# Inverse root and bias addition moved on GpSimd, squares one iteration ahead, one values' product in the next slot, and new PSUM banks

## The chip, the cores and the metric

The kernel runs on one core of a Trainium2 chip. The metric is the time of one execution in microseconds, as the median of several runs. The engines are TensorE (PE, with its weight loads PEld), VectorE (DVE), ScalarE (ACT), GpSimd (POOL) and SyncE (SP), which issues the transfers.

## What is computed

Two layers on 16 sequences of 256 tokens with 256 features. The first is an RMS norm with a scale and shift for each sequence, which come from a quantised projection of a condition; the second is a transformer block with adaptive layer norms, rotary attention over 16 heads and a feed-forward part.

```python
# layer 0 (x: 16 x 256 x 256)
scale, shift = split(quantised(c) @ quantised(w_proj) + b_proj)
x = x * rsqrt(mean(x * x) + 1e-6) * rms_weight * (1 + scale) + shift
# layer 1
h = ada_norm(x, cond, ...)                       # layer norm, then a scale and shift by sequence
q, k, v = heads(h @ wq + bq), heads(h @ wk + bk), heads(h @ wv + bv)
q, k = rotary(q), rotary(k)
out = softmax(q @ k.T / sqrt(16)) @ v
x = x + out @ wo + bo
x = x + gelu(ada_norm(x, cond, ...) @ ff_w1 + ff_b1) @ ff_w2 + ff_b2
```

## The kernel before

The tokens stay in SBUF in a tile `X` from the load to the last layer. A batch is one sequence. The attention part is a pipeline over `b` from -3 to 15 (`pipeline`): iteration `b` does the attention of batch `b`, the maxima of batch `s = b + 1`, the projections of `f = b + 2` and the first norm of `l = b + 3`; iterations 4 to 11 are a loop on the chip, two at a time. Each engine has its own `iteration`, and the order of the calls in it is the order of its queue. A function `live` leaves out batches that don't exist. The feed-forward part follows in a second pipeline (`feed_forward`) that the change doesn't touch.

TensorE's iteration has eight slots, `attend(0)` to `attend(7)`. A slot has four score products (`scores`, into `s2`, which ScalarE's `exp` reads) and four for the maxima of the next batch (`scores_for_max`, into `s1`, which VectorE's `maxima` reduces). `scores` of slot p waits for the exponential of slot p - 1, `scores_for_max` for the maximum of slot p - 1. Between the slots stand four products of values with probabilities (`mix`, into `po`), the transposes that stack keys and queries (`stack`, into the banks `mb`), the projections, the output product (`project_out`) and the transposes of the normalised input (`x_t`).

The fourth `mix` of a batch is issued in the next iteration, in slot 0. ScalarE copies its result (`mix_out`, line 585), SyncE sends the four groups to DRAM and the sums of the exponentials to a tile `sums` (`put_mixed`, lines 321 and 324), VectorE takes their reciprocals (`invert`, line 837), and SyncE and GpSimd bring them together with the values (`get_mixed`, `put_rsum`, `get_rsum`, `scale_mixed`).

The first norm of batch `l`: ScalarE squares and sums `X` (line 664), GpSimd makes the inverse root (`inverse_rms`, lines 420 and 423), VectorE scales `X` by it and by a row that TensorE selects (line 865) and adds another (line 870). Then VectorE takes the statistics, GpSimd the second inverse root (line 504), and VectorE normalises into `xh` (line 911). ScalarE applies the affine (line 710) after the transposes, VectorE and GpSimd split the result for the projection (lines 853 and 433), and `add_bo` (line 441) adds the output bias to `X`.

Three PSUM banks `mb` are shared by sixteen uses an iteration. The table `USES` gives for each use its bank, the batch that it serves (relative to `b`) and the semaphore that tells that it is free again; `bank_free` makes TensorE wait for the use before it of the same bank.

Of the kernel before, what the change touches and what calls it, by code (L numbers as in the profile page):

```python
# [29 lines left out]
ACT = mybir.ActivationFunctionType  # L30
# [36 lines left out]
def build(nc, x_in, cond, cond_t, mask, wproj_t, rows48, vecs, bias_row, rope, ident_in,  # L67
          wqkv_in, wo_in, ada1_in, ada2_in, w1_in, w2_in, out):
    with ExitStack() as ctx:
# [178 lines left out]
        def by(s, per, n):  # L248
            return lambda batch: (s, batch * per + n)

        USES = [(0, 1, by(stk_ready[1], 4, 1)), (1, 1, by(stk_ready[1], 4, 2)),
                (2, 1, by(stk_ready[1], 4, 3)), (0, 1, by(stk_ready[1], 4, 4)),
                (1, 0, by(mrow_ready, 2, 2)), (2, 3, by(x1_ready, 1, 1)),
                (0, 2, by(rotated, 2, 1)), (1, 2, by(rotated, 2, 2)),
                (2, 1, by(mrow_ready, 2, 1)),
                (0, 1, by(v_ready, 1, 1)),
                (1, 2, by(stk_ready[0], 4, 1)), (2, 2, by(stk_ready[0], 4, 2)),
                (0, 2, by(stk_ready[0], 4, 3)), (1, 2, by(stk_ready[0], 4, 4)),
                (2, -2, by(x2_ready, 1, 1)), (1, 3, by(h_f, 1, 1))]
# [22 lines left out]
        def _(sp):  # L282
# [65 lines left out]
            def iteration(b, par, hb):  # L348
                put_mixed(b - 1, 1 - par, 1)
# [5 lines left out]
                if live(b) and live(b + 4):  # L355
                    wait(sp, x_loaded[par], (hb + 2) * 16)
                    load_x(b + 4, par)
# [26 lines left out]
        def _(pool):  # L384
# [29 lines left out]
            def iteration(b, par, hb):  # L414
# [13 lines left out]
                if first(b):  # L428
                    inverse_rms()
# [13 lines left out]
                early = isinstance(b, int) and b < 0  # L443
                if not early:
                    add_bo()
# [3 lines left out]
                if not first(b):  # L449
                    inverse_rms()  # L450
# [54 lines left out]
                if early:  # L505
                    add_bo()
# [60 lines left out]
        def _(act):  # L567
# [19 lines left out]
            def stack(n, par, u, t):  # L587

                if live(n):
                    for h in range(2):  # L590
# [25 lines left out]
            def maxima_row(n, u):  # L616
                if live(n):
                    wait(act, mt_done, 2 * n + u + 1)
                    wait(act, max_in[u], 32 * n)
                    nc.scalar.copy(mrow[32 * u:32 * u + 8, :], bank((U_MT0, U_MT1)[u])[32 * u:32 * u + 8, 0:SEQ]).then_inc(mrow_ready, 1)  # L620

# [29 lines left out]
            def iteration(b, par, hb):  # L651
# [3 lines left out]
                exp(b, 0)  # L655
                mix_out(b - 1, 1 - par, 3)
                stack(s, 1 - par, 1, 0)
                exp(b, 1)
                stack(s, 1 - par, 1, 1)
                if live(l):  # L660
                    wait(act, x_loaded[1 - par], (hb + 2 + par) * 16)
# [631 lines left out]
```

## Time and profile before

| | before |
|---|---|
| median of 3 runs | 618.12 us (618.04 to 618.26) |
| the profiled execution: time | 619.01 us |
| its span, first to last instruction | 617.2 us |
| TensorE busy | 553.4 us (90%) |
| VectorE busy | 402.1 us (65%) |
| ScalarE busy | 375.2 us (61%) |
| GpSimd busy | 361.1 us (59%) |
| main loop, one batch | 21.56 us |

A busy engine's time counts every moment in which an instruction of it ran. A timeline lists instructions in order of time, neighbours of one kind merged; what an engine waited before a row stands in brackets, with the instruction that ended the wait. The span is 1.8 us shorter than the time of the same execution.

### The profile page before, as it was taken

To read this page: it belongs to the slowest core of one execution; us is meant where nothing else is said; L and a number is where in the kernel's file an instruction comes from. 1 tells how busy PE (TensorE), PEld (TensorE's weight loads), DVE (VectorE), ACT (ScalarE), POOL (GpSimd) and SP (SyncE) were. 2 spreads that over 40 slices of the span, in tenths; PEclk is the share of its full clock that TensorE was granted. 3 is DMA by queue.
4 is the path that set the end of the run, shared out by engine and by line. 5 is a ranking of instruction groups with operands and counts; after the bars stand their busy time and mean duration, and the time that the engine had idled before them with its cause. 6 is when DMAs were issued, how large, how long until landed. Compare 5 with 4: busy or idle time off the path is not lost.

```text
span 617.2 us, 15256 instructions
## 1 busy us (share of the span) xinstructions
PE 553.4 (90%) x5469; PEld 452.8 (73%) x5469; DVE 402.1 (65%) x684; ACT 375.2 (61%) x698; POOL 361.1 (59%) x451
## 2 busy tenths in 40 slices
PE   4458899899999999999999998786999999999997
PEld 4236666676677667667766765466999999999997
DVE  6566787788778778777877865524434565665541
ACT  5133677888897888889788877543343343333331
POOL 3363655557555755755575562326777777767764
PEclk9985699999999999999999998876999999999999
DMA  8300011122112112211211211111000000000011
GB/s 272 122 1 1 3 37 54 56 82 79 53 59 72 58 48 80 78 48 58 71 53 54 72 56 43 48 55 53 19 18 19 35 17 17 22 29 17 17 36 35
DMA packets 34894, 31.55 MB, mean 51 GB/s; under 512 B 7266, under 2 KB 33522, under 8 KB 34852
## 3 DMA queue, kind: packets, MB, share of 16 engines
q1 hardware_dynamic: 34852, 30.99, 15.5%
q8 instruction: 26, 0.43, 0.3%
q14 instruction: 16, 0.13, 0.1%
HBM read 17.61 MB, written 12.85 MB: 49 GB/s over the span
## 4 chain that ended last, share of the span: by engine, by line
PE 75%; ACT 7%; DVE 6%; issue 6%; POOL 4%; DMA 1%; SPq 0%; DVEq 0%; ACTq 0%; POOLq 0%
PE mb L984 32%; PE s L984 25%; PE po L984 10%; ACT prob L573 4%; PE mb L1073 3%; ACT stk L596 2%; PE mb L1083 2%; DVE nmax L817 2%; POOL qk L457 1%; PE mb L1138 1%; DMA prob<-in_ada 1%; DVE rot L828 1%; PE mb L1187 1%; DVE rot L826 1%; POOL tok L494 1%
## 5 line engine op out<-in xcount | busy, mean ns | idle before, releaser
L817 DVE TENSOR_REDUCE nmax<-s 128x4 f32<-128x1024 f32 x128 | 156.0, 1219 | 43.8 <-PE s L984 43.7
L573 ACT ACTIVATE prob<-s 128x1024 f32<-128x1024 f32 x128 | 132.5, 1035 | 26.7 <-PE s L984 26.2
L984 PE MATMUL s<-stk 64*128 64x256 f32 x1024 | 107.3, 319 | 15.7 <-ACT prob L573 12.0
L984 PE MATMUL s<-hT,tok 128*128 128x256 f32 x768 | 106.9, 290 | 3.2 <-ACT qk L639 3.2
L984 PEld LDWEIGHTS s<-stk 64*128 64x128 f32 x1024 | 74.6, 194 | 43.5 <-issue 16.0
L984 PE MATMUL mb<-w,stk 128*128 128x256 f32 x768 | 101.9, 282 | 2.1 <-POOL stk L534 2.1
L984 PEld LDWEIGHTS s<-hT,tok 128*128 128x128 f32 x768 | 99.3, 196 | 4.4 <-issue 4.4
L984 PEld LDWEIGHTS mb<-w,stk 128*128 128x128 f32 x768 | 96.2, 190 | 2.6 <-POOL stk L534 2.6
L984 PE MATMUL mb<-wqkv,hT 128*128 128x512 f32 (+1 forms) x384 | 80.2, 351 | 0.0
L596 ACT CAST stk<-mb 128x512 fp32r<-128x512 f32 x128 | 69.2, 597 | 17.4 <-PE mb L1073 16.6
L984 PE MATMUL po<-prob,val 128*32 128x256 f32 x1024 | 70.7, 395 | 0.0
L984 PEld LDWEIGHTS mb<-wqkv,hT 128*128 128x128 f32 x384 | 60.0, 192 | 9.2 <-issue 0.4
L639 ACT ACTIVATE qk<-s,vec 128x256 f32<-128x256 f32 x64 | 26.8, 473 | 63.8 <-PE s L984 63.8
L433 POOL TENSOR_TENSOR hT<-hf,hT 128x512 fp32r<-128x512 f32 x16 | 20.4, 1277 | 75.8 <-DVE hT L853 75.8
L457 POOL TENSOR_TENSOR qk<-rot 128x512 f32<-128x512 f32 x32 | 43.1, 1346 | 36.2 <-DVE rot L828 36.2
L950 DVE CAST stk<-rot 128x512 fp32r<-128x512 f32 x32 | 35.1, 1100 | 37.1 <-ACT rot L639 37.1
L534 POOL TENSOR_TENSOR stk<-qk,stk 128x512 fp32r<-128x512 f32 x32 | 41.5, 1299 | 27.1 <-DVE stk L950 27.1
L639 ACT ACTIVATE rot<-s,vec 128x256 f32<-128x256 f32 x64 | 26.8, 475 | 36.2 <-PE s L984 36.2
L534 POOL TENSOR_TENSOR stk<-rot,stk 128x512 fp32r<-128x512 f32 x32 | 41.4, 1295 | 11.3 <-DVE stk L950 11.3
L1073 PE MATMUL mb<-ident,tok 64*128 64x64 f32 x896 | 44.9, 239 | 0.0
L984 PEld LDWEIGHTS po<-prob,val 128*32 128x32 f32 x1024 | 27.1, 111 | 20.6 <-issue 1.9
L605 ACT CAST tok<-qk 128x512 fp32r<-128x512 f32 x32 | 19.8, 620 | 34.2 <-POOL qk L457 33.6
(137 smaller groups left out, 821.1 us busy)
## 6 DMA issues: line engine op xcount, KB each, us to landing
mixed<-oT SPq DMA_DIRECT2D x32, 256.0 KB, 2.2
X<-in_x SPq DMA_DIRECT2D x16, 256.0 KB, 3.5
on<-mixed SPq DMA_DIRECT2D x32, 128.0 KB
rbc<-rsums SPq DMA_DIRECT2D x32, 128.0 KB
out<-rot SPq DMA_DIRECT2D x16, 256.0 KB, 2.1
prob<-in_ada SPq DMA_DIRECT2D x2, 512.0 KB, 5.8
oT<-in_w SPq DMA_DIRECT2D x1, 1024.0 KB, 9.3
w_raw<-in_w SPq DMA_DIRECT2D x1, 1024.0 KB, 7.3
```

The lines of the kernel that those rows point to most:

```text
L433: g.tensor_tensor(hT[:, par, 1], hf[:], hT[:, par, 0].bitcast(F32), ALU.subtract).then_inc(hT_ready, 1)
L457: g.tensor_tensor(qk[:, t, :], rot[:, t, 0, :], rot[:, t, 1, :], ALU.add).then_inc(summed, 1)
L534: g.tensor_tensor(g_l[:, par, m, :], g_f[i], g_h[:, par, m, :].bitcast(F32), ALU.subtract).then_inc(g_ready, 1)
L573: nc.scalar.activation(prob[:, (p // 2) % 2, 2 * (p % 2):2 * (p % 2) + 2].rearrange("p j t n -> p (j t n)"), s2[:].rearrange("p j t n -> p ...
L596: nc.scalar.copy(stk[:, :, par, 4 * u:4 * u + 4, c:c + STK], src).then_inc(stk_ready[u], 1)
L605: nc.scalar.copy(slots[:, 0, :, 1:3, :], src[:, 0].to_broadcast([P, NH, 2, HD]))
L639: a = nc.scalar.activation(g_f[i][:, u, :], ff_bank(m), ACT.Gelu, bias=vec[:, V_F1 + m:V_F1 + m + 1])
L817: v.tensor_reduce(dst[:, 8 * u:8 * u + 2, :, i:i + 1], s1[:], AX.X, ALU.max, negate=True).then_inc(maxed, 1)
L950: v.tensor_copy(g_h[:, par, 2 * i:2 * i + 2, :], g_f[i]).then_inc(g_hi, 1)
L984: return nc.tensor.matmul(o, lhs, rhs, start=start, stop=stop, skip_group_check=True)
L1073: a = nc.tensor.transpose(bank(halves[h])[:, c:c + STK], src[r, 4 * u + i, :].bitcast(F32), ident[r, r])
L1083: a = nc.tensor.transpose(bank(k)[:, t * P:(t + 1) * P], nmax[:, u, t, :], ident[:])
```

## The change

On GpSimd `inverse_rms` stands first in every iteration, ahead of the lower part of the projection's input, and `add_bo` last (before, from batch 0 on, the addition stood behind that lower part and the inverse root behind `scale_mixed`). On ScalarE the squares of a batch are issued one iteration earlier, behind `mix_out(b, par, 0)`, and the copy of the fourth `mix` and the casts of the stacks in front of it are ordered anew. On TensorE the fourth `mix` stands in slot 1. On SyncE the load of `X` stands first. The table `USES` has new banks.

```diff
-        USES = [(0, 1, by(stk_ready[1], 4, 1)), (1, 1, by(stk_ready[1], 4, 2)),
...
+        USES = [(0, 1, by(stk_ready[1], 4, 1)), (2, 1, by(stk_ready[1], 4, 2)),
...
             def iteration(b, par, hb):
+                if live(b) and live(b + 4):
+                    wait(sp, x_loaded[par], (hb + 2) * 16)
+                    load_x(b + 4, par)
                 put_mixed(b - 1, 1 - par, 1)
...
-                if live(b) and live(b + 4):
-                    wait(sp, x_loaded[par], (hb + 2) * 16)
-                    load_x(b + 4, par)
...
-                if first(b):
-                    inverse_rms()
+                inverse_rms()
                 if live(f):
...
-                early = isinstance(b, int) and b < 0
-                if not early:
-                    add_bo()
                 if last(b):
                     rstd2(0)
                 scale_mixed(b - 2)
-                if not first(b):
-                    inverse_rms()
...
-                if early:
-                    add_bo()
+                add_bo()
...
-            def stack(n, par, u, t):
+            def stack(n, par, u, t, half=None):
...
-                    for h in range(2):
+                    for h in range(2) if half is None else (half,):
...
+            def square(n, loaded, count):
+
+                if live(n):
+                    wait(act, loaded, count)
+                    wait(act, rin_ready, n)
+                    for t in range(NT):
+                        q = nc.scalar.activation(sq_junk[:, t, :], X[:, bass.ds(n * NT + t, 1), :].rearrange("p o n -> p (o n)"),
+                                                 ACT.Square, scale=1.0 / float(np.sqrt(D)), accum_out=ss[:, t:t + 1])
+                    q.then_inc(squared, 1)
...
                 exp(b, 0)
+                stack(s, 1 - par, 1, 0, 0)
+                exp(b, 1)
+                stack(s, 1 - par, 1, 0, 1)
                 mix_out(b - 1, 1 - par, 3)
-                stack(s, 1 - par, 1, 0)
-                exp(b, 1)
                 stack(s, 1 - par, 1, 1)
...
                 exp(b, 3)
                 mix_out(b, par, 0)
+                square(b + 4, x_loaded[par], (hb + 3) * 16)
                 hi(f, 0)
...
-                residual(b - 2)
+                residual(b - 2, mb[2] if last(b) else None)
...
-                    if p == 0:
+                    if p == 1:
                         mix(b - 1, odd, 3)
-                    elif p % 2 == 0:
+                    elif p and p % 2 == 0:
                         mix(b, par, p // 2 - 1)
...
-                project_out(b, b - 2)
+                project_out(b, b - 2, mb[2] if last(b) else None)
```

ScalarE's queue at the start of an iteration in the loop, before. L710 is the affine, L573 an exponential, L585 the copy of a values' product, L596 the cast of a stack, L664 the squares.

```order
L710 ACTIVATE hf<-mb,aff 128x256 x2
L573 ACTIVATE prob<-s 128x1024
L585 COPY oT<-po 128x256
L596 CAST stk<-mb 128x2x4x64 x2
L573 ACTIVATE prob<-s 128x1024
L596 CAST stk<-mb 128x2x4x64 x2
L664 ACTIVATE sq_junk,ss<-X 128x256 x2
L573 ACTIVATE prob<-s 128x1024
L620 CAST mrow<-mb 8x256
```

The same place after the change, from the exponential behind the affine on; the line numbers are those of the changed file (exponential L566, copy L578, cast L589, squares L621).

```order
L566 ACTIVATE prob<-s 128x1024
L589 CAST stk<-mb 128x2x4x64
L566 ACTIVATE prob<-s 128x1024
L589 CAST stk<-mb 128x2x4x64
L578 COPY oT<-po 128x256
L589 CAST stk<-mb 128x2x4x64 x2
L566 ACTIVATE prob<-s 128x1024
L613 CAST mrow<-mb 8x256
L607 CAST onT<-onf 128x512
L566 ACTIVATE prob<-s 128x1024
L578 COPY oT<-po 128x256
L621 ACTIVATE sq_junk,ss<-X 128x256 x2
```

The copy of the fourth values' product stands behind exponential 1 and two single casts, no more behind exponential 0, and the squares stand behind the copy of slot 3.

TensorE's queue from the second half of slot 0 to the stacks behind slot 1, before. The rows with `po` are the fourth values' product, those with `tok` the stacks, those with `s` the score products and the products for the maxima.

```order
L984 MATMUL s<-stk 128x256 [waits maxed,stk_ready0]
L984 MATMUL s<-stk 128x256 x3
L984 MATMUL po<-prob,val 32x256 [waits ot_ready,exped]
L984 MATMUL po<-prob,val 32x256 x7
L984 MATMUL mb<-ident_r,tok 128x64 [waits h_f,stk_ready0]
L984 MATMUL mb<-ident_r,tok 128x64
L1073 MATMUL mb<-ident,tok 128x64 x14
L984 MATMUL s<-stk 128x256 [waits exped]
L984 MATMUL s<-stk 128x256 x3
L984 MATMUL s<-stk 128x256 [waits maxed]
L984 MATMUL s<-stk 128x256 x3
L984 MATMUL mb<-ident_r,tok 128x64 [waits stk_ready1,stk_ready0]
```

And after.

```order
L984 MATMUL mb<-ident_r,tok 128x64 [waits stk_ready0]
L984 MATMUL mb<-ident_r,tok 128x64
L1073 MATMUL mb<-ident,tok 128x64 x14
L984 MATMUL s<-stk 128x256 [waits exped]
L984 MATMUL s<-stk 128x256 x3
L984 MATMUL s<-stk 128x256 [waits maxed]
L984 MATMUL s<-stk 128x256 x3
L984 MATMUL po<-prob,val 32x256 [waits ot_ready,exped]
L984 MATMUL po<-prob,val 32x256 x7
L984 MATMUL mb<-ident_r,tok 128x64 [waits stk_ready1,h_f]
```

The values' product has gone from the front of the first stacks to behind slot 1, and the wait for the affine (`h_f`) from the first stacks to the second.

GpSimd's queue from the end of one iteration into the next, before (L433 the lower part, L441 the bias addition, L406 the scaling of the mixed values, L420 and L423 the inverse root).

```order
L501 TENSOR_TENSOR var<-mv,eps_ln 128x2 [waits mv_ready]
L504 TENSOR_TENSOR rstd<-var,neg_half 128x2 [waits xh_ready,rstd_s]
L427 CAST sel_b<-vec 128x128 [waits ab_done]
L433 TENSOR_TENSOR hT<-hf,hT 128x512 [waits h_hi]
L441 TENSOR_TENSOR X<-X,bias_sb 128x512 [waits xh_ready]
L406 TENSOR_TENSOR onf<-on,rbc 128x512 [waits rsum_in,ont_ready,mix_in1,mix_in0]
L420 TENSOR_TENSOR ss<-ss,eps_rms 128x2 [waits squared]
L423 TENSOR_TENSOR rin<-ss,neg_half 128x2 [waits scaled,rin_s]
```

And after (L432 the lower part, L440 the bias addition).

```order
L495 TENSOR_TENSOR var<-mv,eps_ln 128x2 [waits mv_ready]
L498 TENSOR_TENSOR rstd<-var,neg_half 128x2 [waits xh_ready,rstd_s]
L440 TENSOR_TENSOR X<-X,bias_sb 128x512 [waits xh_ready]
L427 CAST sel_b<-vec 128x128 [waits ab_done]
L420 TENSOR_TENSOR ss<-ss,eps_rms 128x2 [waits squared]
L423 TENSOR_TENSOR rin<-ss,neg_half 128x2 [waits scaled,rin_s]
L432 TENSOR_TENSOR hT<-hf,hT 128x512 [waits h_hi]
L406 TENSOR_TENSOR onf<-on,rbc 128x512 [waits rsum_in,ont_ready,mix_in1,mix_in0]
```

The bias addition follows the root of the layer norm directly, and the inverse root of the first norm has moved in front of the lower part.

## Rows read from the trace of the kernel before

**Rows 1.** The page: busy time of each engine, and TensorE's clock in 40 slices.

```profile
PE 553.4 (90%) x5469; PEld 452.8 (73%) x5469; DVE 402.1 (65%) x684; ACT 375.2 (61%) x698; POOL 361.1 (59%) x451
...
PEclk9985699999999999999999998876999999999999
```

**Rows 2.** Timeline of TensorE: start, us, instruction [idle before it].

```profile
51.66 0.42 PE L984 MATMUL mb<-ident_r,tok 64*128 64x64 f32 x2 [0.48 <-ACT hf L710]
...
264.70 0.74 PE L984 MATMUL s<-stk 64*128 64x256 f32 x8
265.37 1.07 PE L984 MATMUL po<-prob,val 128*32 128x256 f32 x16
...
269.24 0.74 PE L984 MATMUL s<-stk 64*128 64x256 f32 x8 [0.55 <-ACT prob L573]
...
273.13 0.74 PE L984 MATMUL s<-stk 64*128 64x256 f32 x8
...
275.62 1.03 PE L984 MATMUL s<-stk 64*128 64x256 f32 x8
```

**Rows 3.** Timeline of ScalarE in the same iteration.

```profile
264.96 1.02 ACT L710 ACTIVATE hf<-mb,aff 128x256 f32<-128x256 f32 x2 [0.46 <-PE mb L1138]
265.87 1.02 ACT L573 ACTIVATE prob<-s 128x1024 f32<-128x1024 f32 x1
266.77 0.38 ACT L585 COPY oT<-po 128x256 f32<-128x256 f32 x1
267.18 1.07 ACT L596 CAST stk<-mb 128x512 fp32r<-128x512 f32 x2
268.14 1.04 ACT L573 ACTIVATE prob<-s 128x1024 f32<-128x1024 f32 x1
...
270.00 0.46 ACT L664 ACTIVATE sq_junk<-X 128x256 f32 x1
...
273.68 1.03 ACT L573 ACTIVATE prob<-s 128x1024 f32<-128x1024 f32 x1 [0.77 <-PE s L984]
...
276.36 0.62 ACT L605 CAST tok<-qk 128x512 fp32r<-128x512 f32 x1 [1.39 <-POOL qk L457]
...
286.52 1.02 ACT L710 ACTIVATE hf<-mb,aff 128x256 f32<-128x256 f32 x2 [0.46 <-PE mb L1138]
```

**Rows 4.** Timeline of VectorE.

```profile
262.08 0.73 DVE L911 TENSOR_SCALAR xh<-X,mv,rstd 128x256 f32 x2
262.76 1.23 DVE L817 TENSOR_REDUCE nmax<-s 128x4 f32<-128x1024 f32 x1
...
271.17 0.34 DVE L837 RECIPROCAL rsum<-sums 128x32 f32<-128x32 f32 x1
272.17 0.87 DVE L865 SCALAR_TENSOR_TENSOR X<-X,rin,mb 128x256 f32 x2 [0.66 <-POOL rin L423]
...
274.87 1.21 DVE L817 TENSOR_REDUCE nmax<-s 128x4 f32<-128x1024 f32 x1
```

**Rows 5.** Timeline of GpSimd.

```profile
267.12 1.28 POOL L433 TENSOR_TENSOR hT<-hf,hT 128x512 fp32r<-128x512 f32 x1 [4.84 <-DVE hT L853]
```

**Rows 6.** Timeline of SyncE's issues.

```profile
267.18 0.36 SPq L321 DMA_DIRECT2D mixed<-oT  x1
```

**Rows 7.** Timeline of the last iteration and behind it: issue, and reciprocal that waits.

```profile
393.88 0.36 SPq L321 DMA_DIRECT2D mixed<-oT  x1
...
397.52 0.35 DVE L837 RECIPROCAL rsum<-sums 128x32 f32<-128x32 f32 x1 [1.05 <-DMA sums<-oT]
...
415.79 0.36 SPq L321 DMA_DIRECT2D mixed<-oT  x1
...
418.43 0.35 DVE L837 RECIPROCAL rsum<-sums 128x32 f32<-128x32 f32 x1 [2.47 <-DMA sums<-oT]
```

**Rows 8.** Timeline before batch 0, GpSimd and VectorE.

```profile
68.37 1.28 POOL L441 TENSOR_TENSOR X<-X,bias_sb 128x512 f32<-128x512 f32 x1
68.52 1.60 DVE L911 TENSOR_SCALAR xh<-X,mv,rstd 128x256 f32<-128x256 f32 x2
```

More of the change, by code:

```diff
@@ L249, in by @@
             return lambda batch: (s, batch * per + n)
-        USES = [(0, 1, by(stk_ready[1], 4, 1)), (1, 1, by(stk_ready[1], 4, 2)),
[L252 to L259, printed above, removed]
+        USES = [(0, 1, by(stk_ready[1], 4, 1)), (2, 1, by(stk_ready[1], 4, 2)),
+                (1, 1, by(stk_ready[1], 4, 3)), (0, 1, by(stk_ready[1], 4, 4)),
+                (2, 0, by(mrow_ready, 2, 2)), (1, 3, by(x1_ready, 1, 1)),
+                (0, 2, by(rotated, 2, 1)), (2, 2, by(rotated, 2, 2)),
+                (0, 1, by(mrow_ready, 2, 1)),
+                (1, 1, by(v_ready, 1, 1)),
+                (2, 2, by(stk_ready[0], 4, 1)), (0, 2, by(stk_ready[0], 4, 2)),
+                (1, 2, by(stk_ready[0], 4, 3)), (2, 2, by(stk_ready[0], 4, 4)),
+                (0, -2, by(x2_ready, 1, 1)), (1, 3, by(h_f, 1, 1))]
         (U_STK1, U_MT1, U_AB, U_QK, U_MT0, U_V, U_STK0, U_WO, U_XT) = (
@@ L655, in iteration @@
                 exp(b, 0)
+                stack(s, 1 - par, 1, 0, 0)
+                exp(b, 1)
+                stack(s, 1 - par, 1, 0, 1)
                 mix_out(b - 1, 1 - par, 3)
-                stack(s, 1 - par, 1, 0)
-                exp(b, 1)
                 stack(s, 1 - par, 1, 1)
-                if live(l):
-                    wait(act, x_loaded[1 - par], (hb + 2 + par) * 16)
-                    wait(act, rin_ready, l)
-                    for t in range(NT):
-                        q = nc.scalar.activation(sq_junk[:, t, :], X[:, bass.ds(l * NT + t, 1), :].rearrange("p o n -> p (o n)"),
-                                                 ACT.Square, scale=1.0 / float(np.sqrt(D)), accum_out=ss[:, t:t + 1])
-                    q.then_inc(squared, 1)
+                if first(b):
+                    square(0, x_loaded[0], 16)
                 if first(b):
```

## The prediction

> **What bounds the kernel now.** The reading starts on the page: TensorE is busy 90% of the span and no other engine more than 65%, and the granted clock is at 9 tenths or more in nearly all of the main loop [rows 1]. So a gain has to come out of TensorE's gaps, and those have to be found inside one batch, since the loop repeats. I took the timeline of TensorE for the iteration that starts at 264.70 us, and count from there (t = 0 is the first score product, slot 0). The affine on ScalarE goes from 264.96 to 286.52 in the next iteration: a period of 21.56 [rows 3].
>
> Inside the period TensorE shows gaps at four places [rows 2]. Slot 2 (269.24, t = 4.54) waited 0.55 for ScalarE's exponential 1. In slot 4 (275.62) eight products take 1.03 instead of the 0.74 of a slot without a wait: 0.29 of waiting, and VectorE's maximum before it (274.87) ends just then [rows 4]. The stacks ahead of slot 6 wait for GpSimd's lower parts, and slot 6 waits for a maximum again. The gap before slot 2 belongs to ScalarE, the three others to a chain that starts in VectorE: reciprocal 271.17, then 0.66 of idleness until GpSimd's inverse root is there, the scaling of x at 272.17 (t = 7.47), the addition to it, rotation, maximum [rows 4]. Whoever moves that scaling moves slot 4, GpSimd's sums, the stacks and slot 6 by about as much, unless another of their inputs becomes the later one.
>
> **The change, part by part, in one iteration.**
>
> *Inverse root first, squares one iteration ahead.* The root of a batch then stands at the front of GpSimd's long idle time (4.84 us before 267.12 [rows 5]) and ends no wait any more: the 0.66 are free to go. That is the gain that the change can have. On ScalarE the squares (two of 0.46 with their readouts, 270.00 [rows 3]; 0.92 with nothing overlapped) now lie behind exponential 3 and the copy of slot 3. There ScalarE waits for GpSimd's sum anyway: 1.39 before the cast at 276.36 [rows 3]. Cost nothing; with that cover gone, 0.92.
>
> *What is late next.* Without the root VectorE could start the scaling behind the reciprocal. But the reciprocal waits for a transfer that carries the sums of the exponentials, and this transfer hangs on the fourth product of values with probabilities, which the change moves from slot 0 to slot 1. So that chain has to be walked.
>
> *Values' product in slot 1.* Before, this product stood at 265.37 (t = 0.67), its copy on ScalarE started at 266.77 (t = 2.07) and SyncE issued the transfer at 267.18, 0.41 later [rows 2, 3, 6]. Now:
> – Slot 1 waits for exponential 0, which starts at t = 1.17 behind the affine of t = 0.26 [rows 3]. From an exponential's start to the scores that wait for it is 1.10 (268.14 to 269.24 [rows 2, 3]): slot 1 at t = 2.27. TensorE has one product less in front of it and arrives earlier, for nothing.
> – Slot 1's products take 0.67 (264.70 to 265.37 [rows 2]), the values' product some 1.0 and the stacks 0.6 (the timeline's next starts): t = 2.94, 3.94, and slot 2 at 4.54, where it is now. The 0.55 in front of slot 2 are gone and stand before slot 1. Gain nothing.
> – ScalarE: exponential 1 starts 0.55 behind slot 1 (273.13 to 273.68 [rows 2, 3]), t = 2.82, and holds ScalarE for 0.90 (265.87 to 266.77). Then one cast, 0.48 (half of 267.18 to 268.14): 4.20. The values' product is over at 3.94, so ScalarE is the later one. Copy at 4.20, issue on SyncE at 4.61.
> – The transfer: where VectorE waited for it, the reciprocal started 2.64 after the issue in one case (415.79 to 418.43) and 3.64 in another (393.88 to 397.52) [rows 7]. I take 2.64, because the DMA's share, read in tenths of a microsecond, shows the packets of this transfer ending as soon behind the issue in the loop as in that case; 3.64 stays for the range. Reciprocal at t = 7.25, against 6.47 now.
> – The reciprocal lasts 0.34, and VectorE starts the next operation some 0.05 to 0.09 before the end of one (262.08 plus 0.73 is 262.81, the next stands at 262.76 [rows 4]): scaling at t = 7.52, against 7.47 now.
> The root's wait is replaced by the transfer's. Sum for one iteration: +0.05, on 12 iterations (batches 1 to 12 have both the reciprocal and the scaling) +0.6, with bounds of -3.6 and +12 (rivals 1 and 2).
>
> *Bias addition last.* Its time leaves GpSimd's stretch in front of the scaling of the mixed values and enters, with the root, the idle 4.84 [rows 5]: room enough. But VectorE normalises x just then. In the first iterations the addition already stands there: beside GpSimd's addition at 68.37, which takes 1.28, VectorE's two normalisations from 68.52 take 1.60 instead of 0.73 [rows 4, 8]. So they should now take 0.87 more in every iteration. What hides it: the transposes that need them come after the output product, 1.9 behind their start (264.70 less the 0.5 of the transposes, 264.2), so the normalised x at 263.7 is in time by 0.5; the maximum behind it moves from 262.76 to 263.6 and ends near 264.85, and slot 0 needs it half a slot in, at 265.03: in time by 0.2; the residual behind that frees a bank before t = 1, and TensorE waits for exponential 0 until 2.27 anyway. Cost nothing from batch 2 on; in batches 0 and 1, which have no output product to cover it, 0.1 each: +0.2. With the cover gone altogether it would be 0.87 an iteration.
> The Trainium skill, SBUF — State Buffer, section "SBUF: two separate sides", says that VectorE and GpSimd share one port pair under an exclusive lock, so that the loser waits for the winner's whole instruction. It speaks against this change; the trace agrees with the 1.60 against 0.73 above.
>
> *New banks.* The stacks of slot 0 wait no more for ScalarE's affine but for the residual and an old cast. In the loop this lies in front of slot 1 and is hidden. Before batch 0 it was a wait of 0.48 at 51.66 [rows 2]. Part of what is won there falls into slices with a half clock (5 and 6 in the clock's row [rows 1]), whose end need not move along: -0.5, between -1.0 and +1.0. In the last iteration and after it nothing on the path moves.
>
> *The load of x* stands first on SyncE now. It is issued some ten microseconds before its squares need it, and is over when the sums go out: nothing.
>
> **Sum.** +0.6 (loop) + 0.2 (batches 0 and 1) - 0.5 (start) = +0.3 us. The profiled execution has a span of 617.2 and a time of 619.01; the changed one would then have 617.5 and 619.3. Against the median of the runs, 618.12, that is 618.4.
>
> **The rivals.**
> 1. *The chain to the transfer is shorter than walked*, and VectorE scales behind the reciprocal with nothing awaited. Then the 0.29 in slot 4 go and with them all that follows moves up by as much: 12 x 0.3 = 3.6, with the start 3.9: 614.2. For it: all of the 0.66 is plain idleness. Against it: the walk puts the reciprocal 0.8 later, and each step has a row.
> 2. *The transfer takes longer: slower than before.* The wait on the sums is in VectorE's own order, with scaling, rotation and maxima behind it and TensorE's slot 4 behind these. It decides from 2.7 us on between issue and reciprocal; every 0.1 beyond is 1.2 us in all. At 3.64 [rows 7] it is 12 x 1.0: 630.4; at half of that, 624. For it: one of two cases. Against it: in that case other packets ran in between, and the loop has none there.
> 3. *The shared ports are exposed*: the same mechanism as above, with a cover that fails. All of it is 13 x 0.87 = 11, 629.7; by the row at 68.52 this is what the rule of the SBUF page comes to. The thinnest cover is the 0.2 us at slot 0; missed by 0.2 an iteration it is 2.6: 621.
> 4. *The clock at the start.* The slices at half clock end with the beginning of batch 0. An estimate from the clock's row: two slices of 15.4 us near half speed, and if a tenth to a fifth of that time moves to the other level, 3 us either way.
>
> **How the numbers follow.** Forecast (one wait takes the place of the other): 0.40, its own range 617.0 to 620.0. Rival 1, in full or half: 0.30. Rival 2: 0.17. Rival 3: 0.06. Rival 4: 0.07, half to each side. A measurement of this kernel can tell about 0.2% (1.24 us) from no change. Faster: 0.30 + 0.03 = 0.33. Slower: 0.17 + 0.06 + 0.04 = 0.27. Same: 0.40. The range takes in rival 1 whole and the others up to half: 613.5 to 623.0.
>
> **What would show it.** In the changed kernel VectorE's reciprocal should stand behind idleness of about 0.8 that ends with the sums' transfer, the scaling right behind it at t = 7.5, and no idleness should end with the root. Slot 1 should wait for exponential 0, slot 2 for nothing. The normalisation should take 1.6 in every iteration, and the period should be within 0.1 of 21.56. If the scaling stands at 7.2 or before, rival 1 is right; if later than 7.6, rival 2; if transposes or slot 0 wait for VectorE, rival 3. The prediction is wrong if the period moves by more than 0.1 us.

## The result and the profile after

The changed kernel takes 616.37 us (median of 17 runs, 615.37 to 618.98), the kernel before in the same comparison 618.27 (17 runs, 616.76 to 620.5). The ratio is 0.9972, with a 95% interval of 0.9959 to 0.9985: faster by 0.28%, where the forecast was "no change that can be told" at 618.4. The time lies inside the range; the direction was missed. The profiled execution has a time of 616.8 us and a span of 615.0 (before 619.01 and 617.2).

The page of the changed kernel, TensorE's busy time and the granted clock over 40 slices:

```profile
PE 551.0 (90%) x5469; PEld 450.6 (73%) x5469; DVE 414.2 (67%) x684; ACT 377.2 (61%) x698; POOL 362.3 (59%) x451
PEclk9985799999999999999999998977999999999999
```

Against [rows 1] VectorE is busy 12.1 us longer and TensorE 2.4 us shorter, with as many products.

One iteration of the loop, from its timelines. TensorE (start us, us, engine, line, operation, tiles, shape; in brackets the wait before it and what ended it); t counts from the first row:

```profile
263.85 0.75 PE L984 MATMUL s<-stk 64*128 64x256 f32 x8
...
266.17 0.74 PE L984 MATMUL s<-stk 64*128 64x256 f32 x8 [0.61 <-ACT prob L566]
266.84 1.07 PE L984 MATMUL po<-prob,val 128*32 128x256 f32 x16
268.43 0.71 PE L984 MATMUL s<-stk 64*128 64x256 f32 x8
...
275.65 0.50 PE L984 MATMUL s<-stk 64*128 64x256 f32 x4 [0.37 <-DVE nmax L817]
```

ScalarE in the same iteration:

```profile
264.18 1.02 ACT L710 ACTIVATE hf<-mb,aff 128x256 f32<-128x256 f32 x2 [0.54 <-PE mb L1138]
265.10 1.02 ACT L566 ACTIVATE prob<-s 128x1024 f32<-128x1024 f32 x1
...
268.10 0.39 ACT L578 COPY oT<-po 128x256 f32<-128x256 f32 x1
```

SyncE: the issue of the transfer in a written-out iteration (batch 1), then in the loop:

```profile
95.38 0.38 SPq L321 DMA_DIRECT2D mixed<-oT  x1
...
268.52 0.36 SPq L321 DMA_DIRECT2D mixed<-oT  x1
268.94 1.13 SPq L324 DMA_DIRECT2D sums<-oT  x2
```

VectorE, the same two iterations:

```profile
98.03 0.35 DVE L837 RECIPROCAL rsum<-sums 128x32 f32<-128x32 f32 x1 [0.62 <-DMA sums<-oT]
...
261.23 1.69 DVE L911 TENSOR_SCALAR xh<-X,mv,rstd 128x256 f32 x2
...
271.37 0.35 DVE L837 RECIPROCAL rsum<-sums 128x32 f32<-128x32 f32 x1 [0.96 <-DMA sums<-oT]
271.67 0.87 DVE L865 SCALAR_TENSOR_TENSOR X<-X,rin,mb 128x256 f32 x2
```

GpSimd beside VectorE's normalisation:

```profile
261.15 1.28 POOL L440 TENSOR_TENSOR X<-X,bias_sb 128x512 f32 x1
```

The waits of the whole kernel, summed (in all, times, longest):

```profile
DVE rsum L837 <- DMA sums<-oT: 16.0, 16, 2.5
```

The picture is the one that was walked, but for one size. Slot 1 waits 0.61 for the exponential (t = 2.32; forecast 2.27), slot 2 waits for nothing, the copy is at t = 4.25 (4.20) and the issue at 4.67 (4.61). VectorE waits for the sums sixteen times, where it did so twice before, and no longer for GpSimd's root (10.7 us in 14 waits before). The normalisation takes 1.69, because the bias addition runs beside it. What differs is the transfer's step: the reciprocal starts 2.65 behind the issue in the written-out iteration (95.38 to 98.03), as forecast, but 2.85 in the loop (268.52 to 271.37). So the scaling stands at t = 7.82 in this iteration, not 7.52, and slot 4 still waits, 0.37 where it waited 0.29.

The time by stages. A batch counts from the affine at the start of its iteration to the next one's; the last stage before the feed-forward part is that of batches 13 to 15. The 21.56 us a batch of the kernel before is one of two values that alternate in its loop, 21.56 and 21.65; the mean over the eight batches is 21.63:

| stage | before, us | after, us | difference |
|---|---|---|---|
| to the affine at the start of batch 0's iteration | 71.33 | 70.38 | -0.95 |
| four written-out batches | 85.40 | 84.33 | -1.07 |
| eight batches in the loop | 173.00 (21.63 each) | 174.99 (21.87 each) | +1.99 |
| one written-out batch | 21.27 | 21.32 | +0.05 |
| the last ones, to the feed-forward part | 96.90 | 94.63 | -2.27 |
| feed-forward part | 169.30 | 169.35 | +0.05 |

At 351 us, the start of batch 13, the two kernels stand within 0.02 us of each other, and the whole gain comes behind it. The busy time of each engine in the last stage (from:to and length, then busy time and instructions of PE, PEld, DVE, ACT and POOL, granted clock, DMA share, GB/s), of the kernel before:

```profile
351.00:447.90 96.90, 81.82 (x777) 64.38 (x777) 46.65 (x75) 55.66 (x94) 47.14 (x48) 0.88 0.14 46
```

and of the changed one:

```profile
351.00:445.70 94.70, 79.92 (x777) 62.73 (x778) 47.07 (x76) 55.91 (x94) 47.06 (x48) 0.91 0.15 47
```

TensorE runs the same 777 products in 1.9 us less of busy time in it, at a mean granted clock of 0.91 instead of 0.88. It is idle for 15.1 us of the stage before and for 14.8 after, so that nearly all of the gain is in the products themselves. The timeline shows where. Before:

```profile
391.91 0.50 PE L984 MATMUL s<-stk 64*128 64x256 f32 x4
392.34 1.07 PE L984 MATMUL po<-prob,val 128*32 128x256 f32 x16
393.53 0.50 PE L984 MATMUL s<-stk 64*128 64x256 f32 x4
396.52 0.66 PE L1187 MATMUL s<-ident,xh 128*128 128x128 f32 x4 [2.49 <-DVE xh L940]
397.11 0.50 PE L984 MATMUL s<-stk 64*128 64x256 f32 x4
397.54 1.44 PE L984 MATMUL po<-prob,val 128*32 128x256 f32 x16
```

After:

```profile
391.38 0.50 PE L984 MATMUL s<-stk 64*128 64x256 f32 x4
393.00 0.50 PE L984 MATMUL s<-stk 64*128 64x256 f32 x4 [1.12 <-ACT prob L566]
393.43 1.07 PE L984 MATMUL po<-prob,val 128*32 128x256 f32 x16
396.00 0.66 PE L1187 MATMUL s<-ident,xh 128*128 128x128 f32 x4 [1.49 <-DVE xh L940]
...
397.01 1.07 PE L984 MATMUL po<-prob,val 128*32 128x256 f32 x16
...
401.60 0.80 PE L984 MATMUL s<-stk 64*128 64x256 f32 x4 [2.72 <-ACT prob L566]
402.33 1.93 PE L984 MATMUL po<-prob,val 128*32 128x256 f32 x16
```

Before the change the values' product of the last iteration stands in slot 0, and TensorE then idles 2.49 us until VectorE's normalised x is there. With the product in slot 1 TensorE idles about as long in all, but in two pieces: 1.12 in front of slot 1, until exponential 0 is there, and 1.49 behind the product. From slot 0's products to the transposes it is 4.61 us before (391.91 to 396.52) and 4.62 after (391.38 to 396.00). What differs is the granted clock. Before, it falls at 398.1 to the lower of its two levels, 1.2 GHz: the values' product at 397.54 takes 1.44, the one at 403.48 1.93 instead of 1.07, until 408.4. After the change the values' product at 397.01 still takes 1.07, and the clock falls only at 401.0, in the gap of 2.72 us, until 407.8. That is a gain in a place in which the prediction said that nothing moves.

### The profile page after: what moved, and what is told of

Read it like the earlier page. It is cut to its first block, busy times and chain, and to the rows that moved or that the text cites. A ratio compares the mean times of both kernels' runs of the same rounds, so it can differ in the third digit from the quotient of the medians.

```text
span 615.0 us, 15235 instructions
## 1 busy us (share of the span) xinstructions
PE 551.0 (90%) x5469; PEld 450.6 (73%) x5469; DVE 414.2 (67%) x684; ACT 377.2 (61%) x698; POOL 362.3 (59%) x451
## 4 chain that ended last, share of the span: by engine, by line
PE 64%; DVE 10%; issue 8%; ACT 6%; POOL 5%; DMA 3%; SPq 2%; DVEq 0%; ACTq 0%; POOLq 0%
PE mb L984 28%; PE s L984 23%; PE po L984 7%; DVE nmax L817 3%; ACT prob L566 3%; DMA sums<-oT 2%; PE mb L1073 2%; POOL qk L451 2%; DVE rot L826 1%; DVE rot L828 1%; PE mb L1138 1%; PE mb L1083 1%; ACT hf L710 1%; DVE xh L911 1%; PE mb L1187 1%
## 5 line engine op out<-in xcount | busy, mean ns | idle before, releaser
L566 ACT ACTIVATE prob<-s 128x1024 f32<-128x1024 f32 x128 | 132.0, 1031 | 33.1 <-PE s L984 31.0
L589 ACT CAST stk<-mb 128x512 fp32r<-128x512 f32 x128 | 70.3, 591 | 17.0 <-PE mb L1073 16.5
L432 POOL TENSOR_TENSOR hT<-hf,hT 128x512 fp32r<-128x512 f32 x16 | 20.5, 1283 | 44.4 <-DVE hT L853 44.4
L984 PEld LDWEIGHTS po<-prob,val 128*32 128x32 f32 x1024 | 27.1, 110 | 20.4 <-issue 1.5
L412 POOL TENSOR_TENSOR onT<-onf,onT 128x512 fp32r<-128x512 f32 x16 | 20.9, 1308 | 34.0 <-ACT onT L607 34.0
```

Source lines behind the costliest of these rows:

```text
L412: g.tensor_tensor(onT[:, 1], onf[:], onT[:, 0].bitcast(F32), ALU.subtract).then_inc(ont_ready, 1)
L432: g.tensor_tensor(hT[:, par, 1], hf[:], hT[:, par, 0].bitcast(F32), ALU.subtract).then_inc(hT_ready, 1)
L566: nc.scalar.activation(prob[:, (p // 2) % 2, 2 * (p % 2):2 * (p % 2) + 2].rearrange("p j t n -> p (j t n)"), s2[:].rearrange("p j t n -> p ...
L589: nc.scalar.copy(stk[:, :, par, 4 * u:4 * u + 4, c:c + STK], src).then_inc(stk_ready[u], 1)
L984: return nc.tensor.matmul(o, lhs, rhs, start=start, stop=stop, skip_group_check=True)
```

## The experiments

All ratios are to the kernel before, with its 95% interval; periods are of one batch in the loop (21.63 before, 21.87 after). The ratio is not the quotient of two medians, and where the executions spread far the two differ. The kernel before had medians of 618.68 us beside experiments 1 to 4, 618.18 beside 5 to 8 and 617.83 beside 9 to 11, so totals of different experiments are compared by their ratios. The executions of one kernel spread over 1 to 8 us, mostly with the granted clock, so a median of few runs tells about 1 us, while the period agrees to 0.02 between kernels that have the same loop.

**1. The reciprocal behind the scaling.** If the wait on the transfer is what holds the scaling, moving it behind the scaling must free it.

```diff
                 maxima(s, 2)
-                invert(b - 1)
                 ab = bank(U_AB)[:].rearrange(...)
...
                     v.tensor_tensor(x1, x1, ab[:, 1].to_broadcast([P, NT, D]), ALU.add).then_inc(x1_ready, 1)
+                invert(b - 1)
```

> The changed kernel with one line moved: VectorE's reciprocal of the sums stands behind the scaling of x and the addition to it, no more ahead of them. Theory T (transfer): the wait for the sums holds up the scaling; with it gone the scaling starts at 7.0 to 7.1 us behind slot 0 instead of 7.7, slot 4 waits no more, and a batch of the loop takes 21.3 to 21.5 us instead of 21.84: 3 to 5 us less than the changed kernel in all, some 612. Theory P (shared ports): what the loop loses is the normalisation that waits for GpSimd's bias addition (1.69 instead of 0.73); the batch stays at 21.8, 616.

Measured: 611.60 us, ratio 0.9878 (0.9858 to 0.9898); period 21.48. VectorE's timeline:

```profile
270.02 0.87 DVE L864 SCALAR_TENSOR_TENSOR X<-X,rin,mb 128x256 f32 x2 [0.67 <-PE mb L984]
270.93 0.69 DVE L869 TENSOR_TENSOR X<-X,mb 128x512 f32 x1
271.53 0.35 DVE L837 RECIPROCAL rsum<-sums 128x32 f32<-128x32 f32 x1
271.80 0.63 DVE L826 TENSOR_TENSOR rot<-mb,rope_sb 128x512 f32<-128x512 f32 x1
```

The scaling moves from 7.45 behind the affine to 6.8 to 6.9, where it now waits for TensorE's rows; the reciprocal waits for nothing, and the loop gives back 3.1 us. The wait for the transfer was the bound, and one moved line makes the change four times as good by the ratios. It is the fastest of the kernels tried. The profiled execution, the slowest of its five (613.91), is 2.9 us below that of the changed kernel, as the loop says; what the median gains beyond that isn't explained by the trace.

**2. The product back in slot 0**, with all the rest of the change kept:

```diff
-                    if p == 1:
+                    if p == 0:
                         mix(b - 1, odd, 3)
```

(ScalarE's copy goes back in front of the casts and of exponential 1 with it.)

> The changed kernel with the fourth values' product back in slot 0, and ScalarE's copy and casts in their old order. Theory T: the sums are sent 2.1 us earlier, the reciprocal waits for nothing (6.5 behind slot 0), the scaling starts at 7.0 and a batch takes about 21.3 us; slot 2 waits 0.55 for exponential 1 again, at the same time as before. Some 612 to 613. Theory P: 21.84 a batch, 616.

Measured: 615.08, ratio 0.9943 (0.9921 to 0.9964); period 21.37. The loop gains 4.0 us over the change, but the last stage is back at 96.8 us, as before the change. These are two opposite effects of one move: slot 1 costs 0.50 a batch in the loop and gives about 2 us behind it.

**3. The bias addition back in its old place**, which tests the shared ports:

```diff
+                early = isinstance(b, int) and b < 0
+                if not early:
+                    add_bo()
...
-                add_bo()
+                if early:
+                    add_bo()
```

> The changed kernel with the bias addition back behind the lower part of the projection's input (from batch 0 on). The normalisation takes 0.73 again. Theory P: a batch takes 21.6 instead of 21.84, 614. Theory T: nothing waits for the normalisation, 21.84 and 616 to 616.5, within 0.1%.

Measured: 615.73, ratio 0.9943 (0.9926 to 0.9960); period 21.88. VectorE's normalisation:

```profile
261.45 0.74 DVE L915 TENSOR_SCALAR xh<-X,mv,rstd 128x256 f32 x2
```

It takes 0.74 instead of 1.69, and the period is the same to 0.01. The slowdown beside GpSimd's addition is real, and in the loop it is wholly covered. The total is another matter: the ratio is lower than the change's 0.9972. In the profiled executions the difference lies outside the loop, at the start (batch 0 at 69.81 instead of 70.38) and in the last stage (93.3 us instead of 94.6, with a higher granted clock), and the four written-out batches take 0.8 longer. Whether the addition's place has a share in that isn't shown.

**4. Only the product in slot 1, on the kernel before.**

```diff
-                    if p == 0:
+                    if p == 1:
                         mix(b - 1, odd, 3)
-                    elif p % 2 == 0:
+                    elif p and p % 2 == 0:
```

> The kernel before with one part of the change alone: the fourth values' product in slot 1 and ScalarE's copy and casts in their new order. Theory T: both inputs of the scaling come later, the sums as in the changed kernel and the squares too, behind a later stack; scaling at 7.9, a batch at 22.0 instead of 21.6, 4 to 5 us more than before: 622 to 623. Theory P: as before, 618.

Measured: 618.82, ratio 1.0031 (1.0005 to 1.0056), less than expected. The loop does what was expected, 21.94 a batch (+2.5 us over eight); the total doesn't in the profiled execution (618.21), because the last stage is short here too (92.7 us). Its twelve executions are two sets: seven took 618.0 to 619.1, and five 621.1 to 624.8, at mean clocks of 0.953 to 0.959, where the seven have 0.957 to 0.970. What the five lose isn't explained by the clock, and no trace of one was kept.

**5. Only the last iteration's product in slot 1, on the kernel before.** If the clock's fall is decided by TensorE's gaps in the last iteration, this alone must bring the gain, with a loop that is untouched.

```diff
-                    if p == 0:
+                    if p == (1 if last(b) else 0):
                         mix(b - 1, odd, 3)
```

(ScalarE's exponential 1 stands ahead of the copy in that iteration.)

> The kernel before, with the fourth values' product in slot 1 in the last iteration only (and exponential 1 ahead of its copy there). No wait for an operand goes away by this: slot 1 stays where it was and TensorE waits for the normalised x as before. Theory C (clock): TensorE's gap in front of that wait is 1.5 us instead of 2.5, and the half-clock stretch that followed at 398 begins one wait later or not at all: 1 to 2.5 us less than before, 616 to 617.5. Theory R: the shorter end of the changed kernel was the luck of one execution; within 0.1% of before.

Measured: 616.29, ratio 0.9974 (0.9958 to 0.9990); period 21.63; last stage 95.2. TensorE:

```profile
396.07 0.66 PE L1191 MATMUL s<-ident,xh 128*128 128x128 f32 x4 [1.49 <-DVE xh L944]
...
397.09 1.07 PE L988 MATMUL po<-prob,val 128*32 128x256 f32 x16
...
401.67 0.80 PE L988 MATMUL s<-stk 64*128 64x256 f32 x4 [2.72 <-ACT prob L573]
402.40 1.93 PE L988 MATMUL po<-prob,val 128*32 128x256 f32 x16
```

The rows are those of the changed kernel, shifted by 0.07, and the ratio is the same within its interval. What the change brings over all is what this one placement in the last iteration brings; its other parts cancel each other as far as these times tell. Of the 2.2 us by which this profiled execution is shorter than that of the kernel before, 1.7 are in the last stage and 0.49 lie ahead of batch 0, where the two programs are the same: so much a start differs from one execution to another.

The kept traces of all kernels bear the end out. In the four with the product in slot 0 in the last iteration (before, experiments 2, 6 and 7) the last stage takes 96.8 to 98.0 us, with 24 or 27 us of it at the lower clock. In eight of the nine with it in slot 1 it takes 92.7 to 95.2, with 14 or 17 us at the lower clock. The ninth is experiment 9.

**6. Only the new banks, on the kernel before** (the table `USES` of the changed kernel, and the last residual's bank).

```diff
-        USES = [(0, 1, by(stk_ready[1], 4, 1)), (1, 1, by(stk_ready[1], 4, 2)),
+        USES = [(0, 1, by(stk_ready[1], 4, 1)), (2, 1, by(stk_ready[1], 4, 2)),
...
-                residual(b - 2)
+                residual(b - 2, mb[2] if last(b) else None)
```

> The kernel before with the new banks alone. Theory: the iterations before batch 0 lose two waits, and batch 0 begins 0.5 to 1.0 us earlier; the loop stays at 21.6 a batch. 617.7 to 618.7. If the start of batch 0 doesn't move, the 0.95 us by which the changed kernel reached it sooner came from the squares and the root.

Measured: 617.77 (12 runs, 612.46 to 620.00), ratio 0.9970 (0.9947 to 0.9993). The profiled execution reaches batch 0 0.57 earlier, which is about what two executions of the same start differ by (experiment 5), and its first four batches take 0.79 less; the loop is unchanged (21.63). The 0.79 are all in batch 0, 20.60 instead of 21.38, in which the clock's stretch at the lower level ends at 73.6 instead of 77.3; the next three batches take as long as before, to 0.01. The same holds over all kept traces: with the new banks (nine kernels) that stretch ends between 72.0 and 74.9 and batch 0 takes 20.4 to 20.8, with the old ones (four kernels) it ends between 75.8 and 77.3 and batch 0 takes 21.1 to 21.4. The median is 0.4 us lower; four of the twelve executions took 612.5 to 614.8, the others 617.1 to 620.0, so that the median tells little here. The profiled execution is 0.2 us shorter than that of the kernel before (617.0 and 617.2), as its last stage takes 98.0 us; by the ratio it would be 1.9 us. How much the banks bring stays open.

**7. Only the root first, the squares one iteration ahead and the load of x first, on the kernel before.**

```diff
+                if live(b) and live(b + 4):
+                    wait(sp, x_loaded[par], (hb + 2) * 16)
+                    load_x(b + 4, par)
                 put_mixed(b - 1, 1 - par, 1)
...
-                if first(b):
-                    inverse_rms()
+                inverse_rms()
...
                 mix_out(b, par, 0)
+                square(b + 4, x_loaded[par], (hb + 3) * 16)
```

> The kernel before with the inverse root first and the squares one iteration ahead (and the load of x first on SyncE); banks, slot 0 and the bias addition as before. Theory T: the reciprocal waits for nothing, the scaling stands at 7.0 instead of 7.5, and a batch of the loop takes 21.3 to 21.4 instead of 21.6: 2 to 3.5 us less than before, 615 to 616.5. If these parts only work together, no gain.

Measured: 615.07, ratio 0.9936 (0.9917 to 0.9956); period 21.34. This completes a square of four kernels (us for a batch in the loop):

| | root and squares old | root and squares new |
|---|---|---|
| product in slot 0 | 21.63 (before) | 21.34 (this), 21.37 (experiment 2) |
| product in slot 1 | 21.94 (experiment 4) | 21.87 (after) |

Experiment 2 and the changed kernel also have the new banks and the bias addition last, and neither moves the loop by more than 0.01 (experiments 6 and 3). The root gives 0.28 a batch with the early transfer, and 0.07 with the late one. It isn't that the root was worth nothing: its gain was shut in behind the transfer, which slot 1 makes later.

**8. Slot 0 in the loop, slot 1 in the last iteration, reciprocal late**, meant to join the best of all.

```diff
-                    if p == 1:
+                    if p == (1 if last(b) else 0):
                         mix(b - 1, odd, 3)
...
-                invert(b - 1)
...
+                invert(b - 1)
```

(ScalarE's copy and casts are ordered to match here and in experiments 9 and 11.)

> The changed kernel with the fourth values' product in slot 0 except in the last iteration, and the reciprocal behind the scaling and its addition. Theories T and C together: a batch of the loop at 21.1 to 21.35 as with slot 0, or 21.45 as with the late reciprocal alone if another wait bounds it; the end as short as in the changed kernel. 610 to 611.5. If the end's gain isn't real: 613 to 615, as with slot 0 alone.

Measured: 615.33 (12 runs, 613.05 to 620.22), ratio 0.9971 (0.9947 to 0.9996). A miss: period 21.59. The two edits don't add. In slot 0 the sums are early and the reciprocal fills a stretch in which VectorE waits for TensorE's rows; put behind the addition, it stands between that and the rotation, and its 0.3 are on the path.

**9. The same without the late reciprocal.**

```diff
-                    if p == 1:
+                    if p == (1 if last(b) else 0):
                         mix(b - 1, odd, 3)
```

> The changed kernel with the fourth values' product in slot 0 except in the last iteration, the reciprocal where it was. The late reciprocal stood directly in front of the rotation and cost 0.2 us a batch once the sums came early (loop of 21.59 a batch against 21.37). Theory: loop 21.37 as with slot 0, end as with slot 1, 612 to 613.5, 1 to 2.5 below the same kernel with slot 0 everywhere. Rival: the starts and ends are set by when the clock falls, and the total is within 1 us of that kernel (615.1).

Measured: 614.74, ratio 0.9933 (0.9909 to 0.9956); period 21.37 as expected, but the total missed in the median. Its six executions are two sets: 611.92, 612.00 and 613.56 at a mean clock of 0.955 to 0.966, where they were expected, and 615.92 to 616.48 at 0.949 to 0.950. The profiled one is of the second set. TensorE in its last iteration:

```profile
390.21 1.07 PE L987 MATMUL po<-prob,val 128*32 128x256 f32 x16
392.77 1.12 PE L1190 MATMUL s<-ident,xh 128*128 128x128 f32 x4 [1.49 <-DVE xh L943]
393.81 0.80 PE L987 MATMUL s<-stk 64*128 64x256 f32 x4
394.54 1.93 PE L987 MATMUL po<-prob,val 128*32 128x256 f32 x16
```

Here the clock falls at 392.2, inside the gap of 1.49, and stays at the lower level until 405.8. So the split into 1.12 and 1.49 doesn't keep the clock up by itself; the same order of work in the last iteration gets either. Its last stage takes 98.3 us. This bounds what experiment 5 says: in eight of nine profiled executions and in the medians the two shorter gaps go with less time at the lower clock, but they don't guarantee it.

**10. No loop on the chip**, all batches written out, nothing else changed. The late reciprocal could belong to the transfer or to the loop around it.

```diff
-            for b in range(-3, 4):
-                iteration(b, b % 2, b // 2)
-            with eng.Fori(0, (NB - 8) // 2) as i:
...
+            for b in range(-3, NB):
                 iteration(b, b % 2, b // 2)
```

> The changed kernel with batches 4 to 11 written out, no loop on the chip. The reciprocal started 2.77 to 2.86 us behind the issue inside the loop and 2.62 to 2.65 in the written-out iterations of the same trace. Theory L (loop): the 0.15 belongs to the loop's addresses and waits from registers; written out, the scaling starts 7.5 behind slot 0 in every iteration and a batch takes 21.3 to 21.4: about 4 us less, 612 to 613. Theory D: the DMA is slower in the middle of the kernel; 21.87 a batch as in the loop.

Measured: 614.25, ratio 0.9932 (0.9914 to 0.9950). SyncE, then VectorE, in the iteration of the same batch:

```profile
245.20 0.37 SPq L316 DMA_DIRECT2D mixed<-oT  x1
```

```profile
247.83 0.35 DVE L832 RECIPROCAL rsum<-sums 128x32 f32<-128x32 f32 x1 [0.74 <-DMA sums<-oT]
248.10 0.77 DVE L860 SCALAR_TENSOR_TENSOR X<-X,rin,mb 128x256 f32<-128x256 f32 x2
```

From issue to reciprocal 2.63, and 21.36 a batch over the same eight batches: 4.1 us less than the changed kernel. The additional 0.12 to 0.23 belong to the loop, and not to the transfer: in the trace of the changed kernel the semaphore of the sums is complete 2.61 to 2.63 us behind the issue in batches 1 to 3 and 2.62 to 2.65 in the loop. The reciprocal starts 0.02 us behind that when written out, and 0.12 to 0.22 (0.46 in batch 5) in the loop. The chain of work of the changed kernel has what stands between in the loop:

```profile
269.54 1.61 DMA sums<-oT
271.15 0.03 issue
271.18 0.04 DVEq L211
271.22 0.15 issue
```

DVEq is VectorE's sequencer, and L211 the `wait` helper. `invert` waits for the sums and then for `rsum_put`; in the loop the value for the second wait comes from a register operation, which stands behind the first wait. The second wait's semaphore had long been reached. Written out, the values are constants and no such operation is there. All eight batches of the loop have it; no experiment takes it away alone.

The profiled execution is 2.5 us shorter than that of the changed kernel (612.5 and 615.0), not 4.1: batch 0 starts 0.8 later, and in batch 12 the reciprocal came 3.30 behind the issue, once, and made that batch 21.99. In that batch the transfer itself was late, complete 3.28 behind the issue.

**11. Experiments 9 and 10 together.**

```diff
-                    if p == 1:
+                    if p == (1 if last(b) else 0):
                         mix(b - 1, odd, 3)
...
+            for b in range(-3, NB):
                 iteration(b, b % 2, b // 2)
```

> The same two edits together: slot 0 except in the last iteration, and no loop. If both gains add, a batch takes 21.1 to 21.2 and the kernel 610 to 611.

Measured: 613.55, ratio 0.9934 (0.9919 to 0.9949), above what was expected. Over the same eight batches it takes 21.33 each, against 21.36 in experiment 10. Written out, slot 1 costs only 0.03 a batch; in the loop it costs 0.50. The other way round, the loop costs 0.51 a batch with slot 1 (21.87 and 21.36) and only 0.04 with slot 0 (21.37 and 21.33), where the wait for the sums isn't on the path. The expected 21.1 to 21.2, in which both gains add, is a miss: both edits take away the same wait. The stretch of the last iteration is at 2.4 GHz, where experiment 9 was at 1.2:

```profile
392.87 0.66 PE L1185 MATMUL s<-ident,xh 128*128 128x128 f32 x4 [1.49 <-DVE xh L938]
393.45 0.50 PE L982 MATMUL s<-stk 64*128 64x256 f32 x4
393.88 1.07 PE L982 MATMUL po<-prob,val 128*32 128x256 f32 x16
```

## Why the prediction was wrong, point by point

**The mechanism in the loop: right, with one term mis-sized.** "The root's wait is replaced by the transfer's" is what the trace shows, and experiment 1 shows that the transfer decides. The walk held to 0.06 us from slot 1 to the issue. In the written-out batches it held to the end: measured from the affine the reciprocal stands at 6.96 to 6.99 and the scaling at 7.23 to 7.26 (forecast 6.99 and 7.26). Batch 12 takes 21.32 instead of 21.27, the forecast +0.05; batches 1 to 3 get shorter by 0.05, 0.21 and 0.09, which the sum didn't have. The term that failed is the 2.64 from issue to reciprocal for the loop. It had been read from iterations behind the loop [rows 7], and in the loop it is 2.75 to 2.86, once 3.10. The prediction's reason, that the packets end as soon in the loop, was right; VectorE starts later behind them (experiment 10). The scaling moved by 0.20, not 0.05, the batch by 0.24, and eight batches cost 2.0 where the sum had 0.4 for them.

**Bias addition, squares, load of x: nothing in the loop, as forecast.** The normalisation takes 1.69 (forecast 1.6) in the loop, and the cover holds there (experiment 3). No experiment takes the squares or the load of x alone. The page of the Trainium skill named in the prediction, SBUF — State Buffer, "SBUF: two separate sides", gives the mechanism; the trace agrees, 0.74 against 1.69, though the loop's period doesn't change with it. The +0.2 for batches 0 and 1 can't be seen apart from what follows.

**Start: the step failed, and the number fell into its bounds by luck.** Forecast -0.5, within -1.0 and +1.0, for a wait of 0.48 that goes; measured -0.95. The wait is gone, but one on VectorE's maximum stands behind it now:

```profile
49.93 0.25 PE L984 MATMUL mb<-ident_r,tok 64*128 64x64 f32 x2
...
51.46 0.79 PE L984 MATMUL s<-stk 64*128 64x256 f32 x4 [0.45 <-DVE nmax L817]
```

From affine to affine this iteration, the one before batch 0's, takes 20.94 instead of 20.84. Of the -0.95, 0.76 are there at the pipeline's first affine (30.14 and 29.38), and experiment 5 has 0.49 of such a difference with the same program. So no run shows that the change moves the start of batch 0. Then come -1.07 in the written-out batches, which the sum didn't have: -0.72 in batch 0 goes with the clock's stretch at the lower level, which ends at 73.3 instead of 77.3 and does so with the new banks in all kept traces (experiment 6), and -0.35 in batches 1 to 3 with the root, as in experiment 7, where these three batches take 0.75 less.

**The end: wrong, and this turned the sign.** "In the last iteration and after it nothing on the path moves" missed that the moved product also moves in the last iteration, where TensorE isn't full. It saves no time there by its place, as TensorE idles 2.49 us in one piece before and 1.12 and 1.49 in two after; but the clock fell some 3 us later, and the last stage had 17 us at the lower clock instead of 24. That brought 2.3 us in the profiled executions (1.7 in experiment 5), and alone it gives the ratio of the whole change. The term stood at nothing in the sum. The prediction had a rival for the clock, but at the start alone.

**The sum again, with what was measured:** -0.95 - 1.07 + 1.99 + 0.05 - 2.27 + 0.05 = -2.2 in the profiled executions; the medians differ by -1.9.

**The rivals.** Rival 1 (a shorter chain) is not what happened: VectorE waits 0.96 for the sums, and slot 4 still waits, 0.37. Rival 2 is the one that happened in the loop, at a sixth of its full price (2.0 of 12 us): 0.1 to 0.2 beyond the 2.64, in the 8 batches of the loop and not in all 12, and by a later start of VectorE rather than a longer transfer. Its rate, 0.1 a batch for 0.1 of delay, was about right (0.24 for 0.20). Rival 3 fell with experiment 3 as far as the loop goes. Rival 4 happened in part, -0.72 in batch 0, but it looked at one of the two places where the clock moved the time.

**What stays open.** How the 0.1 to 0.2 behind a complete semaphore in the loop divide: the register operation itself takes 0.04 of them, and the rest isn't explained by the trace. What decides, from one execution to the next, at which of the neighbouring gaps the clock falls: experiments 5 and 9 show both outcomes with the same gaps. And how much of the change's total the new banks bring.

## What to carry to other kernels

When an instruction is moved "in every iteration", walk the first and the last iteration as well as the steady one: the move may cost in the full loop and shift the clock's fall where the engine idles, as it did here, +2.0 against -2.3 us. When the wait that ends last is removed, walk the chain of the next one to its end and check whether another part of the same change lengthens it: here the gain of 0.28 a batch and a cost of 0.50 were in one diff, and a line that takes the waiting instruction off the path (experiment 1) was worth more than all of it. Take a duration from the same kind of place as the one it is used for; one from behind the loop was 0.2 us too short inside it.

## What the runs showed of the hardware

An idleness of TensorE in the last iteration in two pieces (1.12 and 1.49 us) instead of one (2.49), and no shorter in all, went with two shorter stretches at the lower clock behind it (398.1 to 408.4 and 422.0 to 432.2 us before; 401.0 to 407.8 and 421.5 to 428.3 after) and with 2.3 us of the time, most of it in the products' own durations and not in waits. It isn't certain from one execution to another: in experiment 9 the clock fell at 392.2, inside the piece of 1.49. VectorE's reciprocal started 0.02 us behind the landing of what it waited for when written out, and 0.12 to 0.22 behind it, with one of 0.46, in a loop on the chip, where a register operation of 0.04 us for a second wait stood between. With that wait on the path the loop as a whole cost 0.5 us a batch (21.87 against 21.36), about as much as any edit here brought; without it, 0.04 (21.37 against 21.33). And executions of one kernel fell into sets by the mean clock: of the changed kernel's 17, ten at a mean clock of 0.958 to 0.967 took 615.4 to 616.8, and seven at 0.950 to 0.956 took 617.3 to 619.0.
